# Two chained LSTM and feed-forward layers: the set-up work and the last output laid out anew

**Profiler page.** The page is one execution under the profiler, slowest core; times in us unless marked ns, Lnnn a source line. Parts: engine busy times, 40 slices in busy tenths (PEclk is TensorE's granted clock), DMA queues, the critical chain, the costliest instruction groups (busy, mean ns, idle before and its releaser), DMA issues.

```text
span 324.5 us, 14743 instructions
## 1 busy us (share of the span) xinstructions
PE 284.4 (88%) x5727; PEld 252.4 (78%) x5727; DVE 263.5 (81%) x1681; ACT 206.6 (64%) x855; POOL 93.9 (29%) x371
## 2 busy tenths in 40 slices
PE   5876888999999999999999999999999998867542
PEld 5454677989898989898989898889899897745431
DVE  3658668788898889898989888888989898876484
ACT  3543545477777777776767676777777776654441
POOL 2164422223232323232323232323232323121341
PEclk9999996555555555555555555555555555555555
DMA  4720000000000000000000000000000000000000
GB/s 134 244 68 8 3 0 5 2 4 3 11 3 12 3 10 5 12 2 6 10 2 13 2 11 4 12 2 12 3 11 6 10 3 12 3 9 2 10 2 17
DMA packets 7826, 5.62 MB, mean 17 GB/s; under 512 B 3401, under 2 KB 6732, under 8 KB 7756
## 3 DMA queue, kind: packets, MB, share of 16 engines
q1 hardware_dynamic: 7468, 4.41, 4.8%
q10 hardware_dynamic: 288, 0.27, 0.2%
HBM read 3.62 MB, written 1.05 MB: 14 GB/s over the span
## 4 chain that ended last, share of the span: by engine, by line
PE 53%; DVE 29%; ACT 11%; issue 5%; DMA 1%; POOL 1%; POOLq 0%; DVEq 0%
PE pre L534 32%; PE pre L508 10%; DVE mixed L1014 6%; DVE h_high L1027 5%; DVE gates L1021 5%; ACT gates L776 4%; ACT cell_tanh L780 4%; DVE inner L1118 3%; PE ps_d L631 2%; PE ps_d L561 2%; PE ps_a L549 2%; DVE h_now L1032 2%; PE ps_c L567 2%; PE pre L592 1%; ACT relus L788 1%
## 5 line engine op out<-in xcount | busy, mean ns | idle before, releaser
L534 PEld LDWEIGHTS pre<-h_high,whb 128*128 128x128 bf16 x3048 | 113.7, 107 | 54.7 <-DVE h_high L1027 45.7
L534 PE MATMUL pre<-h_high,whb 128*128 128x16 f16 x3048 | 127.0, 177 | 27.1 <-DVE h_high L1027 24.2
L418 POOL TENSOR_TENSOR h_low<-h_now,h_high 128x16 f16<-128x16 f32 x256 | 58.4, 228 | 216.6 <-DVE h_now L1032 216.6
L534 PE MATMUL pre<-h_low,whb 128*128 128x16 f16 x2032 | 95.9, 176 | 0.6 <-POOL h_low L418 0.6
L780 ACT ACTIVATE cell_tanh<-gates 128x16 f32<-128x16 f32 x256 | 55.2, 216 | 58.0 <-DVE gates L1021 43.0
L776 ACT ACTIVATE gates<-pre 128x64 f32<-128x64 f32 x256 | 56.6, 221 | 44.7 <-PE pre L534 39.7
L508 PE MATMUL pre<-x_t,wx 128*128 128x128 f32 x200 | 74.5, 482 | 3.0 <-ACT pre L756 1.3
L534 PEld LDWEIGHTS pre<-h_low,whb 128*128 128x128 bf16 x2032 | 75.5, 105 | 1.3 <-POOL h_low L418 0.8
L1014 DVE SCALAR_TENSOR_TENSOR mixed<-gates 128x48 f32<-128x48 f32 x256 | 53.0, 207 | 24.5 <-ACT gates L776 19.5
L1027 DVE TENSOR_TENSOR h_high<-mixed,cell_tanh 128x16 f16<-128x16 f32 x256 | 44.7, 174 | 20.6 <-ACT cell_tanh L780 13.2
L788 ACT ACTIVATE relus<-s,kb,kw 128x128 f32<-128x128 f32 x120 | 57.8, 482 | 0.0
(11 more groups left out here) (165 smaller groups left out, 304.0 us busy)
## 6 DMA issues: line engine op xcount, KB each, us to landing
x_beta<-in_x_tokens SPq DMA_DIRECT2D x4, 256.0 KB, 5.1
out_x<-o_tok SPq DMA_DIRECT2D x16, 64.0 KB
x_t<-in_x_turned SPq DMA_DIRECT2D x5, 192.0 KB, 2.9
wh<-in_L_cond_Wh SPq DMA_DIRECT2D x2, 256.0 KB, 3.3
wx<-in_L_cond_Wx ACTq DMA_DIRECT2D x1, 256.0 KB, 3.3
wx<-in_L_cond_Wx SPq DMA_DIRECT2D x1, 256.0 KB, 4.5
x_t<-in_x_turned SPq DMA_DIRECT2D x1, 64.0 KB, 2.9
beta<-in_L_ffn_norm_beta SPq DMA_DIRECT2D x1, 64.0 KB, 3.0
```

Source lines behind the costliest of these rows:

```text
L418: nc.gpsimd.tensor_tensor(h_low[l][p][:, now], h_now[l][:, :], h_high[l][p][:, now], ALU.subtract).then_inc(part_ready[l][1], 1)
L534: mm = pe.matmul(pre[l][p][:, q, s], whb[l][:, wp, g * D:(g + 1) * D], h_part_of(l, was, part, before), start=False, stop=True, skip_group ...
```

**Starting point.**

| what | value |
|---|---|
| time, median of 3 | 326.23 us |
| the profiled execution, its own time | 326.31 us |
| its span | 324.5 us |
| PE busy | 284.4 us (88%) |
| VectorE (DVE) busy | 263.5 us (81%) |
| ScalarE (ACT) busy | 206.6 us (64%) |
| GpSimd (POOL) busy | 93.9 us (29%) |
| granted PE clock, first six of 40 slices (to 48.7 us) | 0.9 or more |
| granted PE clock from the eighth slice (56.8 us) on | 0.5 |
| the chain that ended last | PE 53%, DVE 29%, ACT 11%, issue 5% |

**Reference program.**

```python
x = x + L0_ffn(lstm(x, cond, L0_Wx, L0_Wh, L0_b), ...)   # x: 16 x 128 x 128
x = x + L1_ffn(lstm(x, cond, L1_Wx, L1_Wh, L1_b), ...)
# lstm, 128 steps:
preact = xw_t + prev_h @ Wh
i, f, o = sigmoid(...); g = tanh(...)
next_c = f * prev_c + i * g
next_h = o * tanh(next_c)
# L0_ffn, per token:
q = where(sig > 0.3, 1, where(sig < -0.3, -1, 0));  sigs = sig + (q - sig)
cluster_sigs = sign(sigs.reshape(8, 8, 128).mean(axis=1))
cluster = argmax(calibrate(xf @ cluster_sigs.T))           # then the best of its 8 tiles
comp = tanh(gelu(xf @ compress_w1 + b1) @ compress_w2 + b2)
hh = relu(comp @ spline_w1[tile] + b1[tile]);  mag = hh @ spline_w2[tile] + b2[tile]
y = layernorm(xf + mag * directions[tile] * output_scale) * gamma + beta
# L1_ffn, per token:
s = xf @ Win + bin;  g = relu(s[..., None] * W1 + b1) @ W2 + b2;  out = g @ Wout + bout
```

**Modification.** Constants, loads and GpSimd's order:

```diff
-FIRST_X_AT, L0_X_AT = [9, 10, 11, 12], [10, 12]
+FIRST_X_AT, L0_X_AT = [8, 9, 10, 11], [10, 12]
...
-X_BETA_FROM = 4
+X_BETA_FROM = 5
+CSUM_AT = [3, 5]
+
+FIRST_BIAS_AT = [(3, 0), (6, 0)]
...
-            sp.dma_start(sig_raw[:, :], io["signatures_turned"]).then_inc(w_ffn0, 16)
+            sp.dma_start(sig_raw[:, :], io["signatures_turned"]).then_inc(w_sig, 16)
             sp.dma_start(score_w[:, SCORES:], io["L0_ffn_compress_w1"]).then_inc(w_ffn0, 16)
...
-            sp.dma_start(beta[:, :], row("L0_ffn_norm_beta").to_broadcast([128, D])).then_inc(w_ffn0, 16)
-            sp.dma_start(gamma[:, :], row("L0_ffn_norm_gamma").to_broadcast([128, D])).then_inc(w_ffn0, 16)
             sp.dma_start(wh[1][:, :], io["L1_cond_Wh"]).then_inc(w_lstm1, 16)
             sp.dma_start(wx[1][:, :], io["L1_cond_Wx"]).then_inc(w_lstm1, 16)
 
             sp.dma_start(x_t[:, 7:10], io["x_turned"][:, 7:10]).then_inc(x_t_loaded[3], 16)
-            for n in range(4):
-                sp.dma_start(x_beta[:, 4 * n:4 * n + 4], io["x_tokens"][:, 4 * n:4 * n + 4]).then_inc(x_loaded[n], 16)
+            sp.dma_start(beta[:, :], row("L0_ffn_norm_beta").to_broadcast([128, D])).then_inc(w_norm, 16)
+            sp.dma_start(gamma[:, :], row("L0_ffn_norm_gamma").to_broadcast([128, D])).then_inc(w_norm, 16)
+            sp.dma_start(x_beta[:, 0:4], io["x_tokens"][:, 0:4]).then_inc(x_loaded[0], 16)
...
+            for n in range(1, 4):
+                sp.dma_start(x_beta[:, 4 * n:4 * n + 4], io["x_tokens"][:, 4 * n:4 * n + 4]).then_inc(x_loaded[n], 16)
...
+                    rows = (STEPS - 1) * B if c.n == LAST else TOK
                     sp.wait_ge(o_ready, c.count(1, 1))
-                    sp.dma_start(out_dram[c.index()], o_tok[p][:, :]).then_inc(out_stored[p], 16)
...
+            sp.wait_ge(o_ready, CHUNKS + 1)
+            sp.dma_start(out_dram[LAST][STEPS - 1:], o_last[TOK - B:, :]).then_inc(last_stored, 16)
...
-                if r.first and (half, after) in ((9, 1), (11, 1)):
+                if r.first and after == 1 and half in CSUM_AT:
 
                     tiles = sig_t[:, :].rearrange("d (c j) -> d c j", c=NC)
-                    if half == 9:
+                    if half == CSUM_AT[0]:
                         pool.wait_ge(sig_ready, 1)
-                    for j in range(1, 4) if half == 9 else range(4, TPC):
+                    for j in range(1, 4) if half == CSUM_AT[0] else range(4, TPC):
...
-                if half % 2 == 1 and after == 1 and 0 <= step - X_BETA_FROM < CHUNKS // 2:
+                if half % 2 == 1 and after == 1 and X_BETA_FROM <= step < X_BETA_FROM + CHUNKS - 1:
 
                     if step == X_BETA_FROM:
-                        pool.wait_ge(w_ffn0, 144)
-                    for n in range(2 * (step - X_BETA_FROM), 2 * (step - X_BETA_FROM) + 2):
+                        pool.wait_ge(w_norm, 32)
+                    n0 = step - X_BETA_FROM
+                    for n in range(n0, n0 + 1 if n0 < CHUNKS - 2 else CHUNKS):
                         pool.wait_ge(x_loaded[n // 4], 16)
                         nc.gpsimd.tensor_tensor(x_beta[:, n], x_beta[:, n], beta[:, :], ALU.add).then_inc(x_beta_ready, 1)
...
-                if t:
+                if 0 < t < STEPS - 2:
                     pool.wait_ge(last_sums_ready, t)
-                nc.gpsimd.tensor_tensor(bent_last[:, :, :], knots_last[:, :, :],
...
                     if on_pool:
                         last_knots(t)
+                    if on_pool and t == STEPS - 2:
+                        last_bent(t)
                     if c.real:
                         low_part(l, c, step_)
-                    if on_pool:
+                    if on_pool and t < STEPS - 2:
                         last_bent(t)
```

TensorE and ScalarE (`ps_b` and `ps_c` are PSUM banks; `outs_last` is 112 rows of one and 128 of the other):

```diff
-            def last_out():
-
-                pe.wait_ge(last_inner_ready, STEPS)
-                pe.matmul(ps_b[:, 0:D], inner_last[:, :], wout2[:, :], start=True, stop=False, skip_group_check=True)
-                pe.matmul(ps_b[:, 0:D], ones3[:, :], biasb[:, CH:], start=False, stop=True,
-                          skip_group_check=True).then_inc(ffn1_ps_ready, 1)
+            def last_bias(at):
+
+                pe.matmul(at, ones3[:, 0:at.shape[0]], biasb[:, CH:], start=True, stop=False, skip_group_check=True)
+
+            def last_out(at, steps):
+
+                pe.wait_ge(last_inner_ready, steps)
+                pe.matmul(at, inner_last[:, 0:steps * B], wout2[:, :], start=False, stop=True, skip_group_check=True).then_inc(ffn1_ps_ready, 1)
...
-                        last_out()
+                        pe.wait_ge(x1t_ready, CHUNKS)
+                        last_bias(outs_last[0])
+                        last_bias(outs_last[1])
+                        last_out(outs_last[0], STEPS - 1)
+                        last_out(outs_last[1], STEPS)
...
-                if half == 13:
-                    act.wait_ge(l1_rest, 1)
-                    nc.scalar.activation(whb[1][:, 1], wh[1][:, :], ACT.Identity).then_inc(l1_scaled, 1)
+                if half in (14, 16):
+                    act.wait_ge(l1_rest, 2)
+                    at = slice(0, 2 * D) if half == 14 else slice(2 * D, 4 * D)
+                    nc.scalar.activation(whb[1][:, 1, at], wh[1][:, at], ACT.Identity).then_inc(l1_scaled, 1)
...
-                if r.first and late:
-                    prepare_lstm1(half)
+                if r.k is None and r.n < 2 and late:
+                    prepare_lstm1(2 * STEPS * r.n + half)
...
-                if here in BIAS0_AT and r.n < CHUNKS - 1:
+                if here in (FIRST_BIAS_AT if r.first else BIAS0_AT) and r.n < CHUNKS - 1:
                     if here == BIAS0_AT[0] and r.n + 1 >= EARLY_FROM:
                         set_early(r - -1)
                     else:
-                        set_bias(0, 1 - p, BIAS0_AT.index(here))
+                        set_bias(0, 1 - p, (FIRST_BIAS_AT if r.first else BIAS0_AT).index(here))
```

VectorE:

```diff
                 if n == 0:
                     dve.wait_ge(w_bias, 32)
                     nc.vector.tensor_scalar(later[:, 0:1], ident[0:3, 0:1], 1.0, None, ALU.subtract)
-                    ready()
                     done(nc.vector.tensor_scalar(later[:, 1:2], ident[0:3, 2:3], -1.0, None, ALU.mult))
                     part_of_rows(0)
+                    dve.wait_ge(w_sig, 16)
+                    done(nc.vector.tensor_scalar(sig_a[:, :], sig_raw[:, :], -0.3, -1.0, ALU.is_lt, ALU.mult))
+                    ready()
+                    done(nc.vector.scalar_tensor_tensor(out=sig_q[:, :], in0=sig_raw[:, :], scalar=0.3, in1=sig_a[:, :],
+                                                        op0=ALU.is_gt, op1=ALU.add))
                 if n == 1:
                     take_off(0)
+                    done(nc.vector.tensor_tensor(sig_a[:, :], sig_q[:, :], sig_raw[:, :], ALU.subtract))
+                    ready()
+                    nc.vector.tensor_tensor(sig_t[:, :], sig_raw[:, :], sig_a[:, :], ALU.add).then_inc(sig_ready, 1)
+                if n == 2:
                     part_of_rows(1)
-                if n == 2:
                     take_off(1)
-                    dve.wait_ge(w_ffn0, 144)
-                    ready()
+                    last_part().then_inc(comp_b_ready, 1)
+                if n == 3:
+                    dve.wait_ge(w_ffn0, 96)
                     done(nc.vector.tensor_scalar(temp[:, :], temp[:, :], 1e-6, None, ALU.add))
-                    ready()
-                    done(nc.vector.reciprocal(half_inv_temp[:, :], temp[:, :]))
-                    ready()
-                    nc.vector.tensor_scalar(half_inv_temp[:, :], half_inv_temp[:, :], 0.5, None, ALU.mult).then_inc(temp_ready, 1)
-                if n == 3:
-                    last_part().then_inc(comp_b_ready, 1)
-
-                    ready()
-                    done(nc.vector.tensor_scalar(sig_a[:, :], sig_raw[:, :], -0.3, -1.0, ALU.is_lt, ALU.mult))
                     nc.vector.memset(hidden2[:, GRID:GRID + 1], 1.0)
                     nc.vector.memset(gelu[:, CH:CH + 1], 1.0)
                     done(nc.vector.tensor_tensor(slopes[:, 0:KNOTS - 1], knots[:, 1:KNOTS], knots[:, 0:KNOTS - 1], ALU.subtract))
                     ready()
+                    done(nc.vector.reciprocal(half_inv_temp[:, :], temp[:, :]))
                     nc.vector.tensor_copy(bends[:, 0:1], slopes[:, 0:1])
                     nc.vector.tensor_tensor(bends[:, 1:KNOTS - 1], slopes[:, 1:KNOTS - 1], slopes[:, 0:KNOTS - 2], ALU.subtract)
-                    nc.vector.tensor_scalar(score_w[:, SCORES:], score_w[:, SCORES:], 0.5 / H_SCALE, None, ALU.mult)
+                    done(nc.vector.tensor_scalar(score_w[:, SCORES:], score_w[:, SCORES:], 0.5 / H_SCALE, None, ALU.mult))
                     done(nc.vector.tensor_scalar(scale2[:, :], scale2[:, :], 2.0, None, ALU.mult))
+                    ready()
```

(75 more changed lines are left out.)

**Effect.** The kernel now needs 0.93% less time.

The kernel after the change takes 323.04 us (median of 4, 322.86 to 323.57); the kernel before, on the same chip, 326.27 us. The ratio is 0.9907, 95% interval 0.9895 to 0.9919: about 3.0 us less by the ratio, 3.2 us by the medians. The profiled execution took 323.03 us, its span is 321.2 us; before it was 324.5 us.

What follows compares the result with a forecast made beforehand. The prediction took the kernel to be bound by the serial LSTM recurrence, with set-up work between its links. 326.2 - 2.3 (front) - 1.0 (end) = 322.9 us, range 321.7 to 324.6.

Steps and rivals of the forecast that it cites:

- 2.3 were forecast: First LSTM's steps from 16.22 to 31.64 us: of 3.24 us lost to set-up, 2.3 us would be won.
- the end: Last steps: earlier `knots_last` 0.8 us, bias matmul off the chain 0.1 us, a little shorter last store; 1.0 us in all.
- The main cause of the gain: First LSTM's six steps: set-up between the chain's links costs 3.24 us; moving it into room recovers 2.3 us.
- What set-up would still cost after the change: First LSTM's steps: 0.4 us for four weight halves before the product, 0.5 us for steps that stay crowded.
- nothing changes from step 18 on: From about 50 us on, PE at 1.2 GHz is nearly full, nothing is changed, so the gain ahead passes through.
- `knots_last` could start as soon as the last scores were there: Last step: with GpSimd's add first, `knots_last` starts near 318.45 instead of 319.24, 0.8 us less.
- the 0.1 us forecast: At the end: the bias matmul behind the 0.79 us output matmul leaves the chain, another 0.1 us.
- The smaller last store: At the end: the last store is a little shorter, within the end's 1.0 us; no separate size given.
- The strongest way to be slower: Clock falls some steps earlier as PE is denser, VectorE halves delay the product, front gain lost: 327.3 us; slower 0.03.

**Why the prediction was right, and where it was not.**

The forecast was 322.9 us, range 321.7 to 324.6, and 323.04 us was measured. That the sum came so near is luck: four misses cancelled. By the trace 3.15 us were won up to step 11 where 2.3 were forecast, 0.6 us at steps 16 and 17 where none was, 0.6 us was given back where none was, and the end gave 0.2 us and not 1.0.

The main cause of the gain is the one that was named: set-up work stood in the in-order queues of the engines in front of the recurrence's operations in the first layer's steps 5 to 11, and the change put it where those queues have room. The six steps from 4 to 10 took 15.42 us before and 12.21 after. The parts were shown one at a time. With the signature, score and table work put back alone the recurrence lost 1.30 us again by step 11 (324.45 us in all): 1.0 us of it where VectorE executed table and routing operations ahead of the next step's mix, 0.3 us where GpSimd's signature sums pushed an addition onto the operation that computes the new c. With the first bias and x matmuls put back alone it lost 0.57 us at step 5 (324.13 us). The halved weight operations alone, on the kernel before, gave 0.2 us by step 7 and 0.6 us more at steps 16 and 17, and took it to 325.61 us. Together (1.30 + 0.57 + 0.23) these make 2.1 of the 3.15 us won by step 11, if parts taken out of the kernel after and parts put into the kernel before may be added. The rest, 1.0 us, was not isolated. By the traces some of it lies in GpSimd's beta additions, one a step instead of two: beside two of them VectorE's copy of 64 table rows took 0.46 us, and with the table work back at its old step but one addition a step 0.20 us. That share is argued, not shown.

What set-up would still cost after the change, 0.9 us, was mis-sized: 0.4 us for the four halves of the weight operations and 0.5 us for steps that stay crowded. The six steps from 4 to 10 lose 0.03 us. The halves that stand before the product (tanh of c times the output gate) fit their gap: VectorE is done with the cell operation at 18.71 and executes a half, and the product starts at 19.00, when the tanh has only just ended (18.97). This miss was 0.9 us too cautious.

That nothing changes from step 18 on was wrong. The beta additions were not in the forecast at all. In the kernel before the last of them ran in step 11, now in step 19, into steps in which both layers run and VectorE is busy for 7.08 of 8.00 us (44 to 52 us). The kernel after gave back 0.6 us there: with the last three made over 4 columns instead of 128, the cell operation and the product beside them took 0.17 and 0.18 us instead of 0.43 and 0.48, and the 0.6 us was not given back in the trace. In the total no more than 0.2 us of it showed (323.02 us, with overlapping intervals), as that execution missed about 0.4 us at steps 16 and 17 and lost 0.3 us later on. The Trainium skill's page SBUF — State Buffer, section Who interferes with whom, states that a VectorE instruction with two SBUF inputs contends with a GpSimd instruction that reads SBUF. The trace agrees: both the cell operation and the product have two such inputs, and both took over twice their time.

The end was forecast at 1.0 us and gave 0.1 to 0.2. The step that failed is that `knots_last` could start as soon as the last scores were there, 0.8 us sooner. Freed of GpSimd's addition, `sums_last` of step six still starts behind another operation in VectorE's own queue: 2.27 us after the last gate activation instead of 2.32. `knots_last` stands behind it and its reduction and starts 2.91 us after the last gate activation instead of 3.06, though the last scores are ready at 2.40. The bias matmul did leave the chain, for the 0.1 us forecast. The smaller last store shortened nothing: from the start of the last addition to the end of the span it is 2.96 us with the 16-row store, 2.90 us with 128 rows.

The 0.6 us won at steps 16 and 17 was not forecast either. It has two parts. In the kernel before, the last 512-wide subtraction ran beside GpSimd's `h_low`, which took 0.60 us instead of 0.22, and PE waited for it; in halves it no longer does, and 0.4 us came at step 17.

```profile
45.01 0.69 DVE L1009 TENSOR_TENSOR whb<-wh,whb 128x512 bf16<-128x512 f32 x1
...
45.17 0.60 POOL L418 TENSOR_TENSOR h_low<-h_now,h_high 128x16 f16<-128x16 f32 x1 [1.96 <-DVE h_now L1032]
```

The other 0.2 us, at step 16, is PE's speed: the pair of 256-column fp32 matmuls in front of the recurrence there took 0.83 us in the kernel after and 1.06 us in the kernel before. Both parts showed only in executions in which PE's large matmuls had become fast by then. PE is nearly full there (3.97 of 4.00 us from 36 to 40 us in the kernel after), so that a long pair of them holds the recurrence. The next pair in the kernel after:

```profile
40.61 0.66 PE L608 MATMUL pre<-x_t,wx 128*128 128x256 f32 x2
```

In the kernel with table and score work put back the same pair was still slow:

```profile
42.28 1.18 PE L608 MATMUL pre<-x_t,wx 128*128 128x256 f32 x2
```

Four of the five variants of the kernel after took 1.18 us for this pair and missed about 0.4 to 0.6 us at steps 16 and 17; the one with only its end put back took 0.67 us and missed 0.1 us. So that much of a difference between two traces is no effect of what was changed. What makes PE's matmuls fast a step sooner or later was not settled, and that the slow pair is the cause of the missing time is read from these traces and was not tested by itself.

The strongest way to be slower was a clock that falls earlier. In the records it did, and it cost nothing in the front, as the last section shows. Its 327.3 us does not come out of the forecast's own numbers: with the 2.3 us of the front taken back whole and the end's 1.0 us kept it would be 325.2 us.

**What to carry to other kernels.**

In this kernel, work put between the links of a latency-bound chain cost almost nothing while the engine's queue did not run past the next link (0.03 us in six steps), and held the chain once it did (a step of 2.82 us instead of 2.03). So count for each step and each engine what stands in the queue, and move whole operations to steps with room. Freeing one input of an operation gains only as much as the next obstacle allows; look first at what the consuming engine executes just ahead of it. And when work leaves one engine's crowded steps, look at what it runs beside: a GpSimd operation that nobody waits for more than doubled the time of VectorE operations on the chain (0.43 and 0.48 us instead of 0.17 and 0.18).

**What was not expected of the hardware.**

The record of the granted clock does not tell how fast PE ran in the front. The kernel after and the same kernel with only its end put back have the same instructions there, and the profile shows this for each (window, length, busy us of PE, PEld, DVE, ACT, POOL, clock, DMA share, GB/s). The kernel after:

```profile
20.00:28.00 8.00, 6.71 (x93) 4.33 (x94) 6.19 (x33) 3.89 (x15) 2.90 (x8) 0.50 0.33 94
28.00:36.00 8.00, 6.74 (x94) 4.46 (x91) 5.90 (x37) 4.54 (x19) 2.70 (x10) 0.50 0.02 5
```

With its end put back:

```profile
20.00:28.00 8.00, 6.71 (x93) 4.34 (x92) 6.20 (x33) 3.88 (x15) 2.89 (x9) 1.00 0.37 105
28.00:36.00 8.00, 6.73 (x93) 4.46 (x91) 5.91 (x37) 4.49 (x19) 2.69 (x10) 1.00 0.02 3
```

Granted 0.50 (1.2 GHz) in one, 1.00 (2.4 GHz) in the other, and PE is busy for the same time; a pair of 256-column matmuls near 30 us took 1.20 us in both, and the starts of the steps differ by no more than 0.05 us from step 4 to step 15. In both the pairs become fast (0.66 and 0.67 us) after a stretch from 36 to 40 us in which PE of the kernel after was busy for 3.97 of 4.00 us. The same holds for the kernel before: its granted clock is 0.9 or more up to 48.7 us, yet its pair at 30.28 us took 1.20 us as well. The speed is to be read from the durations of one shape of matmul, not from the record alone. The Trainium skill's page TensorE: Matmul & The Clock Gate, section Seeing it yourself, says that such clock events in traces have been observed to be unreliable on trn2 and should be cross-checked; these two traces agree.
